# Issuing the twelve stacked-operand loads of a batch one every second unit

### What does this kernel compute?

```python
x = x + _L0_xattn_ref(ctx_1024, _layernorm(x), ctx_1024, Wk, bk, Wq, bq, Wc, bc)
    # kp = k @ Wk.T + bk; qp = q @ Wq.T + bq; 16 heads
    # att = softmax(einsum('bhqd,bhkd->bhqk', qh, kh) / sqrt(16)); y = att @ vh; y @ Wc.T + bc
x = x + _L0_ffn_ref(_layernorm(x), router_w, router_bias, gate_w, up_w, down_w, sgate_w, sup_w, sdown_w)
    # top 4 of 32 experts by softmax of the router, silu(gate) * up, down, plus a shared expert
```

### Which lines change?

In the batches after the first, the six K loads were issued at offset 10 and the six Q loads at offset 15. Now the twelve are issued singly at offsets 8, 10, ... 30, K first. What each of K and Q waits for is waited for ahead of its first block. The first batch's half loads are as they were.

```diff
+STACK_FROM, STACK_GAP = 8, 2
...
-            def stack(b, name, c=None):
...
+            def stack_block(b, name, i):
+
+                if i == 0:
+                    n = projection_no(b, name, 1)
                     sp.wait_ge(parts_out[1 - n % 2], 8 * (n + 1))
...
+                    sp.wait_ge(parts_out[n % 2], 16 * (n // 2 + 1))
+                    if b >= 2:
+                        sp.wait_ge(s_full, UNITS * BG * (b - 1))
                 dst, which = (qs[b % 2], Q_PART) if name == "Q" else (ks[b % 2], K_PART)
...
+                sp.dma_start(dst[i * HD:(i + 1) * HD, :, :],
+                             parts_d[b, int(name == "Q"), which[i]].rearrange("(h d) t -> d h t", d=HD))\
+                    .then_inc(opnd[b % 2], 16)
...
                 if 1 <= b + 1 < B and (b or u):
-                    if u == 10:
-                        stack(b + 1, "K")
-                    if u == 15:
-                        stack(b + 1, "Q")
+                    block, odd = divmod(u - STACK_FROM, STACK_GAP)
+                    if 0 <= block < 2 * BLOCKS and not odd:
+                        stack_block(b + 1, "KQ"[block // BLOCKS], block % BLOCKS)
```

More of the change, by code:

```diff
@@ L477, in store_parts, with stack_half @@
                              part[n % 2][:, :, :]).then_inc(parts_out[n % 2], 16)
-            def stack(b, name, c=None):
-                n = projection_no(b, name, 1 if c is None else c)
-                if c is None:
+            def stack_half(b, name, c):
+                n = projection_no(b, name, c)
+                sp.wait_ge(parts_out[n % 2], 16 * (n // 2 + 1))
+                dst, which = (qs[b % 2], Q_PART) if name == "Q" else (ks[b % 2], K_PART)
+                for i, s in enumerate(which):
+                    sp.dma_start(dst[i * HD:(i + 1) * HD, c * H // C:(c + 1) * H // C, :],
+                                 parts_d[b, int(name == "Q"), s, c * P:(c + 1) * P].rearrange("(h d) t -> d h t", d=HD))\
+                        .then_inc(opnd_first[c], 16)
+            def stack_block(b, name, i):
+                if i == 0:
+                    n = projection_no(b, name, 1)
                     sp.wait_ge(parts_out[1 - n % 2], 8 * (n + 1))
-                sp.wait_ge(parts_out[n % 2], 16 * (n // 2 + 1))
-                if b >= 2:
-                    sp.wait_ge(s_full, UNITS * BG * (b - 1))
+                    sp.wait_ge(parts_out[n % 2], 16 * (n // 2 + 1))
+                    if b >= 2:
+                        sp.wait_ge(s_full, UNITS * BG * (b - 1))
                 dst, which = (qs[b % 2], Q_PART) if name == "Q" else (ks[b % 2], K_PART)
[L488 to L494, removed]
+                sp.dma_start(dst[i * HD:(i + 1) * HD, :, :],
+                             parts_d[b, int(name == "Q"), which[i]].rearrange("(h d) t -> d h t", d=HD))\
+                    .then_inc(opnd[b % 2], 16)
             def shift_rows(g):
@@ L508, in _ @@
                         if b == 0:
-                            stack(b, name, c)
+                            stack_half(b, name, c)
                             if (name, c) == ("K", 1):
```

### What did one profiled run look like?

How to read it: one execution, slowest core, us unless ns; L and a number is a source line. 1 busy time by engine, 2 the same in 40 slices (tenths; PEclk the granted TensorE clock), 3 DMA queues, 4 the chain that set the end, 5 groups by cost and what they waited for, 6 DMA issues and landing times. The chain is left out here.

```text
span 642.2 us, 11216 instructions
## 1 busy us (share of the span) xinstructions
PE 531.6 (83%) x2875; PEld 300.4 (47%) x2876; DVE 390.1 (61%) x1239; ACT 311.3 (48%) x641; POOL 288.1 (45%) x385
## 2 busy tenths in 40 slices
PE   2667956999698985897989898978999899899991
PEld 0222212233233332232433455547888788788650
DVE  1457964868577866688683337235555555555386
ACT  1221734676265753464558212127677666767300
POOL 4705350152611572501433037716666666666372
PEclk9967997999799989798899999989999999999997
DMA  9797592029900189200101894965455555544592
GB/s 209 163 200 156 107 135 24 27 83 130 126 2 26 50 152 237 71 2 18 70 1 54 332 430 169 297 159 151 144 156 152 156 153 149 155 148 142 192 409 102
DMA packets 59510, 90.55 MB, mean 141 GB/s; under 512 B 7478, under 2 KB 50262, under 8 KB 58966
## 3 DMA queue, kind: packets, MB, share of 16 engines
q1 hardware_dynamic: 49494, 66.69, 42.4%
q0 software_dynamic: 7680, 21.37, 9.6%
q10 hardware_dynamic: 2304, 2.10, 1.0%
HBM read 55.56 MB, written 34.28 MB: 140 GB/s over the span
## 5 line engine op out<-in xcount | busy, mean ns | idle before, releaser
L1247 DVE TENSOR_REDUCE mx<-m_bank 128x1 f32<-128x512 f32 x256 | 167.3, 683 | 83.2 <-PE m_bank L672 81.6
L858 ACT ACTIVATE weights<-s_bank 128x512 f32<-128x512 f32 x256 | 141.7, 604 | 116.3 <-PE s_bank L660 115.5
L660 PE MATMUL s_bank<-weights 99*128 99x512 bf16 x256 | 99.7, 397 | 23.9 <-DMA weights<-mrow 22.9
L672 PE MATMUL m_bank<-weights 96*128 96x512 bf16 x256 | 102.2, 407 | 12.0 <-DVE mx L1247 6.5
L1066 POOL DMA_INDIRECT choice_rows<-late,dest_k x96 | 94.3, 982 | 35.1 <-POOL dest_k L1058 24.4
L778 PE MATMUL m_bank<-late,early 128*128 128x128 f32 x768 | 102.9, 278 | 0.0
L778 PEld LDWEIGHTS m_bank<-late,early 128*128 128x128 f32 x768 | 94.7, 194 | 0.3 <-issue 0.2
L1027 POOL DMA_INDIRECT slot_rows<-xrow,slot_i x64 | 62.5, 976 | 54.1 <-DVEq L1235 34.5
L686 PE MATMUL o_bank<-weights 128*32 128x512 f32 x512 | 72.8, 642 | 0.0
L660 PEld LDWEIGHTS s_bank<-weights 99*128 99x128 bf16 x256 | 25.6, 101 | 86.7 <-ACT weights L858 31.2
L1364 DVE TENSOR_TENSOR late<-m_bank,late 128x128 f32<-128x128 f32 x96 | 28.0, 292 | 57.5 <-ACT late L900 57.5
(11 more groups left out here) (159 smaller groups left out, 769.3 us busy)
## 6 DMA issues: line engine op xcount, KB each, us to landing
late<-slot_rows SPq DMA_DIRECT2D x96, 134.0 KB, 2.1
weights<-in_wall SPq DMA_DIRECT2D x4, 3072.0 KB, 21.2
weights<-parts SPq DMA_DIRECT2D x36, 256.0 KB, 13.8
weights<-choice_rows SPq DMA_DIRECT2D x16, 512.0 KB, 10.8
parts<-early SPq DMA_DIRECT2D x16, 384.0 KB, 2.5
slot_rows<-zeros SPq DMA_DIRECT2D x33, 134.0 KB
weights<-parts SPq DMA_DIRECT2D x24, 128.0 KB, 4.4
early<-in_ctxT SPq DMA_DIRECT2D x4, 512.0 KB, 5.2
```

What stands on the lines that cost most here:

```text
L660: pe.matmul(s_bank[s % S_BANKS][:, :], ks[b % 2][0:ROWS, h, t * P:(t + 1) * P], qs[b % 2][0:ROWS, h, :], start=True, stop=True).then_inc(s ...
L672: pe.matmul(m_bank[n % M_BANKS][:, :], qs[b % 2][0:SHIFT_ROW, h, t * P:(t + 1) * P], ks[b % 2][0:SHIFT_ROW, h, :], start=True, stop=True). ...
L858: act.activation(expo[s % P_RING], s_bank[s % S_BANKS][:, :], ACT.Exp, scale=SCALE).then_inc(exp_done, 1)
L1247: dve.tensor_reduce(mx[:, g % 2, t * GH + j:t * GH + j + 1], m_bank[n % M_BANKS][:, :], AX.X, ALU.max, negate=True).then_inc(m_done, 1)
```

### What were the times without the change?

| | us |
|---|---|
| median of 3 runs | 645.89 (641.83 to 647.01) |
| the profiled execution, its span | 643.98, 642.2 |
| PE, DVE, ACT, POOL busy | 531.6, 390.1, 311.3, 288.1 |
| PE busy of the stretch 73 to 87 us, granted clock | 12.33 of 14, 1.00 |
| PE busy of the stretch 87 to 105 us, granted clock | 8.01 of 18, 0.72 |
| DMA share in these two stretches | 0.97, 0.77 |
| PE waiting at L660 for `weights<-mrow`, in all | 22.9 |

### What was expected?

The prediction took transfers to bound the kernel where the change acts, with TensorE waiting 22.6 us in all for shift rows. Gains of 8 + 5.7 + 7.5 = 21 us gave 625 us, range 619 to 633 us.

### Faster or slower?

The edit saved 3.2% of the run time.

| | before | after |
|---|---|---|
| median (range) | 646.03 us (641.83 to 647.01) | 628.65 us (619.57 to 630.41) |
| ratio, 95% interval | | 0.9678 [0.9601, 0.9755] |
| the profiled execution, its span | 643.98, 642.2 | 630.41, 628.6 |

The ratio rests on the executions of 619.57 and 627.69 us; the other two, one of them the profiled one, lay more than 1.5% above the fastest, so the profile shows 13.6 us of span where the ratio says about 21.

A forecast was written before the change was run, and what follows sets the result against it.

The forecast's parts named there:

- No even spacing: In SyncE's queue: as its loop waits for no slot's number, the twelve loads go in bursts of 1, 8 and 3.
- First overlap: First batch with operands loaded ahead: the offset 32 wait nearly goes, a wait at offset 37 appears; gain 8 us, not 10.
- the last three loads end at 98.6 us: First case: eleven loads at 2.24 us each from 74 us put their end there; offset 37 then waits for them.
- Second overlap: Second case: all of the 5.2 us wait at offset 32 and some half a microsecond of slow matmuls go; 5.7 us.
- there is more slack: Second case: reason given for gaining all of the 5.2 us stall and some half a microsecond of slow matmuls.
- Third overlap: Third case: about 8 us, less perhaps 1 for a new wait at offset 37; entered in the sum as 7.5 us.
- The same sum as in the first bounds the gain: Third case: gain bounded by its 7.4 us stall and the slow matmuls behind it, about 8 us.
- All later work hangs on the end of attention: After attention: the whole 21 us saved in the three cases reaches the kernel's time.
- The way to the other side: Shift rows land no sooner, three late loads follow at 6.7 us, offset 37 starts about 1 us later each; about 649 us.
- The three terms: Gains forecast for the three batches whose operands are loaded ahead: 8, 5.7 and 7.5 us, summed to 21 us.

### Why was the prediction right, and where its terms were not?

The forecast was 625 us, in a range of 619 to 633 us, and the kernel took 628.65 us. The main cause is the one named: before, a 12 KB transfer of shift rows was issued behind twelve loads of 256 KB and TensorE stood 9.99, 5.18 and 7.39 us for it, in one overlap of batches each, at offset 32, where the scores first need these rows; now three of the loads are issued behind it, and the waits are 3.27, 0.70 and 4.58 us. That is 14.0 us less waiting; 1.9 us of new waits for the loads themselves, at offset 37, take some of it back, and the attention became 13.1 us shorter. With nothing else moved but those three loads put directly ahead of the shift rows again, the kernel took 639.71 us and the waits were 6.48, 5.78 and 6.72 us. With the kernel before changed only so that three loads followed the shift rows, it took 632.15 us against 647.00 us.

- **No even spacing.** It had said bursts of 1, 8 and 3, since SyncE's loop waits for no slot. The trace shows just that. Three bursts of 6, 3 and 3, with the cut at the same place and no early load, shortened the attention by 14.1 us in the trace, the change itself by 13.1 us, so the gain needs no spacing.
- **First overlap, 8 us forecast, 5.8 us measured.** The mechanism held; the size was off in this trace. The step that failed is "the last three loads end at 98.6 us". They ended at 100.94 us, as late as the whole batch did before (100.89 us). One load had been issued 4.8 us earlier than before, but the eight behind it, with one transfer of 134 KB among them, took (94.25 - 73.73) / 8 = 2.57 us each, not 2.24 us; only the last three took (100.94 - 94.25) / 3 = 2.23 us. With the first load alone put early, TensorE went on at 101.33 us: the early load bought nothing there. Part of the miss is spread between executions: in the kernel that differs from the change only in the third overlap, this piece was 7.4 us shorter than before (65.52 against 72.87 us), with a wait of 0.80 us. In either case the gain is not a shorter transfer. It is the work of offsets 32 to 37, which now runs beside the last three loads.
- **Second overlap, 5.7 us forecast, 4.4 us measured.** The wait of 5.18 us shrank to 0.70 us, and the matmul behind it takes 0.39 us where it took 0.61 us, since the granted clock no longer falls: it was 0.50, the 1.2 GHz level, from 173 to 177 us before, after a stall of TensorE, and is 1.00 in the stretch 163 to 167 us now. A new wait of 1.43 us for the loads, at offset 37, took part of it back. The forecast had none there ("there is more slack"); that was the error, and the kernel that is the same in this overlap had this wait too (1.29 us).
- **Third overlap, 7.5 us forecast, 3.0 us measured at most.** This is the largest miss. "The same sum as in the first bounds the gain" left out that 1.5 MB of the shared expert's weights is also issued ahead of these shift rows and was not moved by the change. A wait of 4.58 us stayed. With the three loads of the shared expert's weights issued behind the last Q load, that wait was gone, the stretch was 6.0 us shorter than with the change (118.51 against 124.47 us), and the kernel took 624.04 us. Even the kernels whose wait had come back were 2.2 us or more shorter here than the kernel before, so most of the 3.0 us may not be the change's.
- **"All later work hangs on the end of attention."** This held: from the issue of the experts' weights to the end it was 286.5 us before (642.2 - 355.7) and 286.2 us after (628.6 - 342.4). In the other kernels it lay between 285.5 and 288.2 us.
- **The way to the other side** had the shift rows landing as late as ever, with the three loads behind them. They landed 6.6 us earlier in the first overlap (94.25 against 100.89 us), since three loads fewer stood ahead.

The three terms sum to 21 us, and the ratio 0.9678 of 646 us is 21 us as well; the medians differ by 17.4 us. In the trace, against 13.1 us, each of the terms was too large. That the sum came out near is thus partly luck, in the spread between executions (619.57 to 630.41 us).

What stays open: the kernel with the three loads directly ahead is 1.1% faster than the one before, and the one with the first load alone early 0.5%, while their first two overlaps together were no shorter in the trace. So some 8 of the 17 us or so by the medians do not hang on the order of those three loads and the shift rows alone. For the kernel with the three directly ahead the trace spreads its 4.4 us over the start (1.1), the third stretch (2.2) and the end (1.0), and no run isolates them. For the one with the early load the trace is of its slowest execution, 1.9 us longer than that of the kernel before, and shows no gain to place.

### What carries over to other kernels?

Look at what is issued ahead of a small transfer that an engine will wait for, not only at how much is moved. Large loads that are needed later go behind it, even if they then end no sooner: the wait moves to their own point of use, and the work between the two points runs meanwhile. A schedule by loop index is no schedule on a queue without waits; read the real bursts from its timeline, and look for other traffic ahead of the same point.

### What did the runs show of the hardware that was not expected?

- **Another queue is no overtaking lane.** Shift rows issued by ScalarE at 88.71 us, with the twelve loads left as before on SyncE's queue, were waited for 9.82 us, against 9.99 us by SyncE. They were counted on a queue of their own (q10, 45 packets more, 15 for each overlap). Of the first 15 none moved from 88 to 96 us, 1 from 96 to 99 us and 13 from 99 to 100 us. The Trainium skill, "DMA: Bandwidth & Descriptors", section "Issuing engines are not separate DMA queues", says that issuing from several engines only saves the issuing time; the runs agree: the wait stayed, and the kernel took 643.24 us against 647.00 us before in the same session. Its section "Queues, rings and completion order" says that each DMA engine takes turns between its queues packet by packet. By that rule the 12 KB, once in their queue, would have passed the backlog; this trace shows otherwise, and here the measurement decides. Whether they were held in that queue or ahead of it, the trace does not show.
- **The rate of one and the same transfer varies.** With the DMA engines equally busy (share 1.14 to 1.15) the stretch 78 to 90 us moved 136 GB/s in the kernel before, 134 with the shift rows on ScalarE, 131 with the loads in bursts of 6, 3 and 3, 129 with the shared expert's weights issued after the last load and with the last three loads directly ahead of the shift rows, 126 with the first load early and 124 with the change. Each figure is of one execution. Two of these kernels, the change and the one with the shared expert's weights moved, are the same in this stretch and still moved 124 and 129 GB/s, so 5 of the 12 GB/s between the extremes need no other reason than the spread between executions. The four at the low end all issue a load at offset 8, but no run isolates that.
